# Norm roots as a power of minus one half on GpSimd instead of square roots on ScalarE

**Trace summary.** One profiled execution on the slowest core, in us unless ns is written; L12 is line 12 of the kernel. 1 busy time (PEld: TensorE's weight loads), 2 busy tenths in 40 slices (PEclk: granted clock), 3 DMA queues, 4 the chain that ended last, 5 costly groups with the idle time before them and its releaser, 6 DMA issues.

```text
span 1399.3 us, 22807 instructions
## 1 busy us (share of the span) xinstructions
PE 1240.8 (89%) x8528; PEld 591.6 (42%) x8548; DVE 741.4 (53%) x1503; ACT 955.2 (68%) x1428; POOL 438.8 (31%) x368
## 2 busy tenths in 40 slices
PE   5769988999789899799979989988989998969998
PEld 2336555565546466556512212212222222235665
DVE  2238887878669898878800123321330122057776
ACT  5214444434277787333389998999899999958885
POOL 4414554545044344575560000000000000034552
PEclk9889999999999999999989999999999999999999
DMA  9896889998210000013211111111000000000001
GB/s 253 137 124 122 129 147 143 130 135 125 31 42 1 1 1 1 1 60 112 85 33 41 44 39 30 31 31 31 23 24 23 24 24 23 1 1 8 26 30 61
DMA packets 74148, 81.45 MB, mean 58 GB/s; under 512 B 8368, under 2 KB 62256, under 8 KB 74032
## 3 DMA queue, kind: packets, MB, share of 16 engines
q1 hardware_dynamic: 74032, 79.93, 29.2%
HBM read 54.73 MB, written 25.17 MB: 57 GB/s over the span
## 4 chain that ended last, share of the span: by engine, by line
PE 32%; ACT 10%; issue 8%; POOL 4%; DVE 4%; another core or an unknown queue 1%; SPq 0%; DMA 0%; ACTq 0%; POOLq 0%; DVEq 0%
PE psum L1723 12%; ACT prob L1760 7%; PE psum L1711 6%; PE psum L1261 4%; POOL prob L1513 4%; PE psum L1231 3%; PE psum L1746 2%; PE psum L1732 1%; PE psum L1241 1%; DVE x L384 1%; PE psum L1739 1%; DVE oT L1779 1%; PE psum L979 1%; PE psum L1249 0%
## 5 line engine op out<-in xcount | busy, mean ns | idle before, releaser
L1760 ACT ACTIVATE prob<-psum 128x1024 f32<-128x1024 f32 x512 | 476.8, 1139 | 26.1 <-PE psum L1711 24.8
L1723 PE MATMUL psum<-prob,v_all 128*32 128x512 f32 x2048 | 279.0, 617 | 1.4 <-issue 1.4
L1711 PE MATMUL psum<-q_stack,k_stack 51*128 51x512 f16 x1024 | 177.3, 392 | 26.9 <-ACT prob L1760 13.1
L1358 POOL TENSOR_TENSOR hidden<-gate 128x512 f32<-128x512 f32 x64 | 75.1, 1173 | 272.0 <-ACT gate L1282 267.2
L1711 PEld LDWEIGHTS psum<-q_stack,k_stack 51*128 51x128 f16 x1024 | 39.6, 94 | 278.9 <-ACT prob L1760 257.5
L1779 DVE COPY oT<-psum 128x512 f32<-128x512 f32 x32 | 22.1, 692 | 228.2 <-PE psum L1723 228.2
L959 PE MATMUL psum<-xT,w_first 128*128 128x512 f16 x512 | 121.4, 382 | 9.5 <-ACT gate L1000 4.9
L1169 POOL TENSOR_TENSOR total<-total,square_h 128x512 f32<-128x512 f32 x56 | 81.8, 1461 | 127.3 <-ACT square_h L1020 118.2
L718 DVE TENSOR_TENSOR scored<-psum,decay 128x512 f32<-128x512 f32 x128 | 85.5, 683 | 28.5 <-PE psum L558 28.2
L460 POOL TENSOR_TENSOR tq_diff<-tq_mag,tq_raw 128x512 f32<-128x512 bf16 x8 | 9.3, 1166 | 277.3 <-DVE tq_mag L451 277.3
L525 PE MATMUL psum<-xT,w_qkvu 128*128 128x512 f32 x128 | 69.1, 671 | 9.5 <-DMA w_qkvu<-in_w_qkvu 9.4
(11 more groups left out here) (184 smaller groups left out, 2178.7 us busy)
## 6 DMA issues: line engine op xcount, KB each, us to landing
parts_dram<-parts SPq DMA_DIRECT2D x32, 384.0 KB, 3.8
q_stack<-parts_dram SPq DMA_DIRECT2D x96, 128.0 KB, 9.3
k_stack<-parts_dram SPq DMA_DIRECT2D x96, 128.0 KB, 10.0
parts_dram<-parts SPq DMA_DIRECT2D x32, 256.0 KB, 2.8
q_stack<-parts_dram SPq DMA_DIRECT2D x96, 64.0 KB, 2.1
k_stack<-parts_dram SPq DMA_DIRECT2D x96, 64.0 KB, 2.1
xT<-in_xT SPq DMA_DIRECT2D x8, 512.0 KB, 8.6
x<-in_x SPq DMA_DIRECT2D x4, 1024.0 KB, 12.1
```

Source lines behind the costliest of these rows:

```text
L1358: e.tensor_tensor(M.hidden[:, b % HRING, :], gate, gate, ALU.mult).then_inc(signals["re_h"], 1)
L1711: m = e.matmul(pairs[r][:, h * N:(h + 1) * N], A.k_stack[head_rows(h), s, pair, kb * P:(kb + 1) * P], A.q_stack[head_rows(h), s, pair, th ...
L1723: m = e.matmul(bank[OUT_BANK][j * HP:(j + 1) * HP, :], v_all[:, b * TB + kb, unit * HU + j, :], A.prob[:, n % 3 * 2 + j // 2, j % 2 * N:(j ...
L1760: e.activation(A.prob[:, buf, :], pairs[k % 3][:, :], ACT.Exp, scale=SCORE_SCALE).then_inc(signals["a_exp"], 1)
```

**Timings so far.**

| | before |
|---|---|
| time, median of 3 runs (lowest, highest) | 1405.56 us (1397.38, 1410.78) |
| profiled execution: its own time, its span | 1401.06 us, 1399.3 us |
| PE busy | 1240.8 us (89%) |
| ACT busy | 955.2 us (68%) |
| DVE busy | 741.4 us (53%) |
| POOL busy | 438.8 us (31%) |
| mean granted TensorE clock | 0.968 |

**Task.**

```python
def _layernorm(x, axis=-1, eps=1e-05):
    m = jnp.mean(x, axis=axis, keepdims=True)
    v = jnp.var(x, axis=axis, keepdims=True)
    return (x - m) / jnp.sqrt(v + eps)

# L0_attn: linear attention, 16 heads of 16, with decay; q and k through SiLU
o = o * jax.lax.rsqrt(jnp.mean(o * o, axis=-1, keepdims=True) + EPS)
o = u * o
return o @ W_out.T
# L0_ffn: ternary weights
h = jax.nn.silu(gate) * up
hn = rms_norm(h)            # xf * rsqrt(mean(xf * xf) + eps)
# L1_attn: rotary positions, softmax(q k / 4) v, 16 heads
# L1_ffn: ternary weights
h = jnp.square(jax.nn.relu(h))
hn = _rms_norm(h)

x = _layernorm(x + _L0_attn_ref(x, ...))
x = _layernorm(x + _L0_ffn_ref(x, ...))
x = _layernorm(x + _L1_attn_ref(x, ...))
x = _layernorm(x + _L1_ffn_ref(x, ...))
```

**Modification.** The 52 roots of the norms (28 of layer norms, 24 of RMS norms) leave ACT. For a layer norm Pool adds epsilon and raises to the power minus one half, which replaces ACT's root and DVE's reciprocal; for the first attention's RMS norm likewise. For the MLPs' RMS norms DVE scales and adds epsilon from PSUM, and Pool raises to the power. The two roots of the weight scaling in the gated MLP stay on ACT.

```diff
+        power = sb("minus_half", [P, TB], F32)        # filled with -0.5 by Pool
...
-        def ln_root(act, stage, slot, t0, n, slot_free):
-            act.wait_ge("ln_aggr", stage * NT + t0 + n)
-            act.wait_ge("ln_x", slot_free)
-            act.e.activation(std[:, slot, 0:n], mv[:, slot, 0:n, 1], ACT.Sqrt, bias=ln_eps[:, :], scale=1.0).then_inc(signals["ln_std"], 1)
+        def ln_root(pool, stage, group, slot, t0, n, slot_free):
+            pool.wait_ge("ln_aggr", stage * NT + t0 + n)
+            pool.wait_ge("ln_x", slot_free)
+            pool.e.tensor_scalar(std[:, slot, 0:n], mv[:, slot, 0:n, 1], LN_EPS, None, ALU.add).then_inc(signals["ln_std"], 1)
+            pool.wait_ge("ln_std", group + 1)
+            pool.e.tensor_tensor(rstd[:, slot, 0:n], std[:, slot, 0:n], power[:, 0:n], ALU.pow).then_inc(signals["ln_rstd"], 1)
 
         def ln_apply(dve, group, slot, t0, n):
             e = dve.e
-            dve.wait_ge("ln_std", group + 1)
-            e.reciprocal(rstd[:, slot, 0:n], std[:, slot, 0:n]).then_inc(signals["ln_rstd"], 1)
             dve.wait_ge("ln_rstd", group + 1)
...
# linear attention, the root of the RMS norm: ACT's and DVE's steps go, Pool's come
-                    e.activation(L.inv[:, s % 2, :], L.msq[:, s % 2, 0, :], ACT.Sqrt, bias=attn_eps[:, :], scale=1.0 / D).then_inc(signals["rms_root"], 1)
-                    e.reciprocal(L.inv[:, s % 2, :], L.inv[:, s % 2, :]).then_inc(signals["rms_inv"], 1)
+                elif kind == "root":
+                    s, = a
+                    pool.wait_ge("o_meansq", 3 * (s + 1))
+                    pool.wait_ge("y_added", GRP * (s - 1))
+                    e.tensor_scalar(L.msq[:, s % 2, 0, :], L.msq[:, s % 2, 0, :], 1.0 / D, ATTN_EPS, ALU.mult, ALU.add).then_inc(signals["rms_root"], 1)
+                    pool.wait_ge("rms_root", s + 1)
+                    e.tensor_tensor(L.inv[:, s % 2, :], L.msq[:, s % 2, 0, :], power[:, 0:GRP], ALU.pow).then_inc(signals["rms_inv"], 1)
...
# gated MLP (the ReLU MLP likewise): ACT's root becomes DVE's scaling and Pool's power
-                    e.activation(M.root[:, g % 2, :], bank[mlp_ring.bank("inverse", g)][:, 0:GRP], ACT.Sqrt,
-                                 bias=rms_eps[:, :], scale=1.0 / MLP).then_inc(signals["mi_root"], 1)
-                    e.reciprocal(M.inv[:, g % 2, :], M.root[:, g % 2, :]).then_inc(signals["mi_inv"], 1)
+                    e.tensor_scalar(M.root[:, g % 2, :], bank[mlp_ring.bank("inverse", g)][:, 0:GRP], 1.0 / MLP, rms_eps[:, :],
+                                    ALU.mult, ALU.add).then_inc(signals["mi_root"], 1)
...
+                    pool.wait_ge("mi_root", g + 1)
+                    pool.wait_ge("my_added", GRP * (g - 1))
+                    e.tensor_tensor(M.inv[:, g % 2, :], M.root[:, g % 2, :], power[:, 0:GRP], ALU.pow).then_inc(signals["mi_inv"], 1)
...
# rotary stage: the last layer norm of the gated MLP, in Pool's queue behind the product and the fill of tile 0
                         pool.wait_ge("rq_cos", t + 1)
                         e.memset(stack[t % 2 * QK_AT:t % 2 * QK_AT + MROWS], value).then_inc(signals["rows_set"], 1)
                         pool.wait_ge("rows_set", t + 1)
+                elif kind == "ln_before":
+                    ln_root(pool, 1, LN_GROUP[1] + SEGS - 1, (SEGS - 1) % 2, (SEGS - 1) * GRP, GRP, ln_free(1, SEGS - 1))
```

More of the change, by code:

```diff
@@ L229, in program @@
         group_ones = sb("group_ones", [P, P], BF16)
-        ln_eps = sb("ln_eps", [P, 1], F32)
-        attn_eps = sb("attn_eps", [P, 1], F32)
+        power = sb("minus_half", [P, TB], F32)
         x = sb("x", [P, NT, D], F32)
@@ L607, in linear_act @@
             e = act.e
-            act.wait_ge("eps_set", 2)
             act.wait_ge("const_in", 16)
@@ L727, in linear_dve @@
                     e.tensor_tensor(g, g, o, ALU.mult).then_inc(signals["o_gated"], 1)
-                    dve.wait_ge("rms_root", s - 1)
+                    dve.wait_ge("rms_inv", s - 1)
                     e.tensor_reduce(L.msq[:, z, unit, :], L.square[:, n % 2], AX_X, ALU.add).then_inc(signals["o_part"], 1)
@@ L740, in linear_dve @@
                     s, = a
-                    dve.wait_ge("rms_root", s + 1)
-                    e.reciprocal(L.inv[:, s % 2, :], L.inv[:, s % 2, :]).then_inc(signals["rms_inv"], 1)
                     dve.wait_ge("rms_inv", s + 1)
@@ L766, in linear_pool @@
             e = pool.e
-            for tile, value in ((ln_eps, LN_EPS), (attn_eps, ATTN_EPS)):
-                e.memset(tile[:, :], value).then_inc(signals["eps_set"], 1)
+            e.memset(power[:, :], -0.5).then_inc(signals["eps_set"], 1)
             for n, zeroed in enumerate((L.kv_next[:, :, :, :, :, :], L.kv_first[:, :, :, :, :])):
                 e.memset(zeroed, 0.0).then_inc(signals["zero_kv"], 1)
-            pool.wait_ge("eps_set", 2)
+            pool.wait_ge("eps_set", 1)
             pool.wait_ge("zero_kv", 2)
@@ L807, in linear_pool @@
                     e.tensor_tensor(out, out, L.kv_new[:, i % 2].rearrange("p k (h d) -> p k h d", d=HD), ALU.add).then_inc(signals["kv_set"], 1)
+                elif kind == "ln":
+                    s, = a
+                    ln_root(pool, 0, s, s % 2, s * GRP, GRP, ln_free(0, s))
+                elif kind == "root":
+                    s, = a
+                    pool.wait_ge("o_meansq", 3 * (s + 1))
[3 more added lines that the diff above has]
+                    e.tensor_tensor(L.inv[:, s % 2, :], L.msq[:, s % 2, 0, :], power[:, 0:GRP], ALU.pow).then_inc(signals["rms_inv"], 1)
                 elif kind == "quant":
@@ L984, in mlp_act @@
         def mlp_act(act):
-            e, M, stage = act.e, mlp[0], 1
+            e, M = act.e, mlp[0]
             for kind, *a in mlp_order.steps:
@@ L1000, in mlp_act @@
                     e.activation(M.gate[:, b % 3, :], mlp_bank(b, 0), ACT.Silu).then_inc(signals["mh_gate"], 1)
-                elif kind == "ln_before":
-                    ln_root(act, 0, (SEGS - 1) % 2, (SEGS - 1) * GRP, GRP, ln_free(0, SEGS - 1))
                 elif kind == "scale":
@@ L1020, in mlp_act @@
                     e.activation(out, h, ACT.Square).then_inc(signals["mh_sq_act"], 1)
[L1021 to L1025, removed]
-                    e.activation(M.root[:, g % 2, :], bank[mlp_ring.bank("inverse", g)][:, 0:GRP], ACT.Sqrt,
-                                 bias=rms_eps[:, :], scale=1.0 / MLP).then_inc(signals["mi_root"], 1)
-                elif kind == "ln":
-                    g, = a
-                    ln_root(act, stage, g % 2, g * GRP, GRP, ln_free(stage, g))
         def scale_dve(dve, phase):
@@ L1138, in mlp_dve @@
                     g, = a
-                    dve.wait_ge("mi_root", g + 1)
-                    e.reciprocal(M.inv[:, g % 2, :], M.root[:, g % 2, :]).then_inc(signals["mi_inv"], 1)
+                    dve.wait_ge("mi_sum", g + 1)
+                    if g >= 2:
+                        dve.wait_ge("mi_inv", g - 1)
+                    e.tensor_scalar(M.root[:, g % 2, :], bank[mlp_ring.bank("inverse", g)][:, 0:GRP], 1.0 / MLP, rms_eps[:, :],
+                                    ALU.mult, ALU.add).then_inc(signals["mi_root"], 1)
                 elif kind == "ln":
@@ L1159, in mlp_pool @@
                     scale_pool(pool, *a)
+                elif kind == "ln_before":
+                    ln_root(pool, 0, SEGS - 1, (SEGS - 1) % 2, (SEGS - 1) * GRP, GRP, ln_free(0, SEGS - 1))
+                elif kind == "inverse":
+                    g, = a
+                    pool.wait_ge("mi_root", g + 1)
+                    pool.wait_ge("my_added", GRP * (g - 1))
+                    e.tensor_tensor(M.inv[:, g % 2, :], M.root[:, g % 2, :], power[:, 0:GRP], ALU.pow).then_inc(signals["mi_inv"], 1)
+                elif kind == "ln":
+                    g, = a
+                    ln_root(pool, 1, LN_GROUP[1] + g, g % 2, g * GRP, GRP, ln_free(1, g))
                 elif kind == "split":
@@ L1285, in relu_act @@
                     e.activation(M.parts[:, g % SLOTS, 0, hb, :], M.gate[:, b % 3, :], ACT.Square).then_inc(signals["re_hi"], 1)
-                elif kind == "ln_before":
-                    ln_root(act, 2, (B - 1) % 2, (B - 1) * TB, TB, ln_free(2, B - 1))
                 elif kind == "split":
@@ L1297, in relu_act @@
                     e.activation(M.total[:, g % 2, :], bank[SQ_BANK], ACT.Copy).then_inc(signals["re_total"], 1)
[L1298 to L1307, removed]
         def relu_dve(dve):
@@ L1328, in relu_dve @@
                     g, = a
-                    dve.wait_ge("mi_root", SEGS + g + 1)
-                    e.reciprocal(M.inv[:, g % 2, :], M.root[:, g % 2, :]).then_inc(signals["mi_inv"], 1)
+                    dve.wait_ge("mi_sum", SEGS + g + 1)
+                    dve.wait_ge("mi_inv", SEGS + g - 1)
+                    e.tensor_scalar(M.root[:, g % 2, :], bank[relu_ring.bank("inverse", g)][:, 0:GRP], 1.0 / (MLP * HP), rms_eps[:, :],
```

(22 more changed lines are left out.)

**Effect.** Change in run time: +2.0%.

The changed kernel takes 1435.19 us, the median of 4 runs (1433.05 to 1437.14), against 1404.11 us for the kernel before in its 4 runs: a ratio of 1.0197, 95% interval 1.0166 to 1.0229. The ratio is estimated over the runs and is not the quotient of the two medians: by it the kernel is slower by some 28 us, by the medians by 31 us. The profiled execution took 1433.28 us, its span is 1431.5 us.

The account below looks back on a forecast made before the run. TensorE was taken to set the pace mostly, in the attention ScalarE with TensorE. Gains 9 + 3 + 3 + 1.3 less losses 3 and 2 made about 11 us, from 1405.56 to 1394 us, range 1382 to 1406.

Parts of the forecast that it names:

- The softmax attention gains 9 us, three times the two loads on the chain: Softmax attention: two table loads of 1.28 us each, root and hand-overs leave the chain, about 3 us in each of three batches.
- The rotary stage loses 3 us behind a fill on Pool, less what the applies shrink: Rotary stage: the root stands behind a 3.53 us fill on Pool; about 3 us lost, less shrinkage of VectorE's 7.58 us.
- A power takes under 1 us: Roots moved to Pool: no profile row showed a power there, so each was assumed to take under 1 us.
- The gated MLP gains 3 us, since TensorE waited 4.9 us for the gate: Gated MLP: eight pairs of table loads go, but TensorE waited only 4.9 us for the gate; 3 us gained.
- The last stage gains 1.3 us, and the hand-overs there and at the end lose 2: Last stage, the ReLU MLP: its first table load goes, 1.3 us gained; hand-overs there and at the very end lose 2 us.
- The linear stage gains 3 us: Linear attention: seven table reloads ahead of the SiLU go; TensorE is busy otherwise, so 3 us of their 9.0 count.
- Slower if DVE stalls 2 us at each of 16 roots in the linear and the last stage: 1420 us: Linear attention and last stage: slow or queued Pool powers stall VectorE; with rotary's 3 us, 1420 us; slower by over 1%: 0.08.

**Why the prediction was wrong.**

The prediction was 1394 us, 11 us faster; the kernel took 1435.19 us, 31 us slower by the medians (ratio 1.0197, interval 1.0166 to 1.0229).

The main cause is the order of Pool's queue in the two MLPs. In each group DVE scales the RMS mean, and only then does Pool make the RMS power (1.02 us) and behind it the layer norm's sum and power (0.23 and 1.04 us), although the layer norm's input was ready 1.9 us before the scaling. In the gated MLP DVE, in its own order, waited 2.47 us for that in six of the eight groups, and its four applies then ran beside Pool's backlog, 3.41 us instead of 1.38. In the ReLU MLP it hardly waited for the layer norm's factor, but its applies ran beside Pool's products in the same way, 3.54 us. With the layer norm's root put ahead of the RMS power, the same work, the kernel took 1419.1 us (ratio 1.0081, interval 1.0064 to 1.0097), 16 us less; with the all-reduces replaced by plain products, the same exchange took it from 1424.24 to 1405.81 us. In the gated MLP the exchange took away most of the wait and of the stretch (DVE's waits for the layer norms' factors 22.1 to 7.5 us, the applies 24.2 to 14.0), in the ReLU MLP the stretch alone (the waits for powers stayed at 16.5 and 16.7 us, the applies fell from 27.4 to 19.5).

Point by point:

- *The softmax attention gains 9 us, three times the two loads on the chain.* Right: 533.3 to 522.7 us, 10.6 gained, and TensorE's wait for the exponentials fell from 13.1 to 4.6 us.
- *The rotary stage loses 3 us behind a fill on Pool, less what the applies shrink.* Right in kind and nearly in size: DVE waited 8.69 us, the applies fell from 7.58 to 1.38 us, and the stage lost 2.0 us.
- *A power takes under 1 us.* A little over: 1.01 to 1.08 us for four columns. That alone was no large error.
- *The gated MLP gains 3 us, since TensorE waited 4.9 us for the gate.* This step failed: the stage lost 15.2 us. The sum counted what PE had waited for ACT, and charged nothing there for DVE's wait in its queue. TensorE's wait for DVE's product rose from 2.5 to 14.7 us, of which 8.0 us in one wait while Pool stood behind an all-reduce.
- *The last stage gains 1.3 us, and the hand-overs there and at the end lose 2.* Failed by size: it lost 15.1 us. There DVE waited 16.5 us for Pool's powers, where it had waited 6.7 us for ACT's roots, its applies took 27.4 us instead of 15.3, and Pool stood 16.0 us waiting for DVE's scaling ahead of its powers. The exchange of the two roots gave back 9.3 us of it.
- *The linear stage gains 3 us.* Failed: it was 10.5 us longer in the one profile, of which a single wait of PE, 8.2 us, came from Pool standing idle for 6.92 us behind an all-reduce, with the next root behind it. Before, the same kind of idleness (7.3 us behind the second all-reduce) was waited for by nobody. With the all-reduces replaced by plain products in both kernels the distance fell from 31 to 22.8 us by the medians, but by the ratios only by 3 us, which lies within the intervals; with the layer norm's root first as well it fell from a ratio of 1.0081 to 1.0027, some 7 us. So this is the second cause, and its size is open. TensorE also waited 28.8 us for the fetched keys instead of 23.9, for a reason that was not followed. Of the seven table loads that the sum counted there, six went. The stage's length also scattered by 7 us between profiles of the same code.
- *Slower if DVE stalls 2 us at each of 16 roots in the linear and the last stage: 1420 us.* The mechanism was in part the one that came: Pool's powers did stand behind other work, and the last stage did lose. But it needed no power of several microseconds, it struck the gated MLP, which the sentence had not, as hard as the last stage, and it brought the slowed applies. Its sum is off too: 16 times 2 us and 3 us against gains of 16.3 us make 1424 us, not 1420.

That DVE's applies slow down beside Pool is shown: with Pool held until they were done they took 1.38 us again, and the two MLPs took 4.4 and 4.5 us less, though the time, 1430.53 us (interval of the ratio 1.0146 to 1.0180), doesn't set that part apart with certainty. The Trainium skill, SBUF — State Buffer, section "Who interferes with whom", has DVE and GpSimd share one port pair: a `tensor_scalar` in a two-port mode and a GpSimd instruction exclude each other, and the later one blocks until the first is done. The trace fits it: one apply took 0.40 us by itself and up to 1.49 us beside Pool's sums, though no row shows in which mode it ran.

**What to carry to other kernels.**

Before a step is moved to another engine's queue, read what the receiver will be waiting for when the step's input is ready: a root that is ready early must not stand behind one whose input comes last, and exchanging the two here was worth 16 us. Price the engine that waits for the result, not only the one that is relieved: ACT lost 58 us of busy time, of which the attention gained 10.6 us, while DVE came to wait 58.3 us for Pool's layer norm factors where it had waited 19.5 us for ACT's roots. When a step is added behind a library step such as an all-reduce, look for the idle stretch behind it that nobody waited for so far: here it was 6.9 us.

**What the runs showed of the hardware.**

In the changed kernel's profile a power on Pool took 1.01 to 1.08 us on a tile of 128 x 4, by the means of its groups, and 1.67 us on 128 x 8, against 0.23 us for adding a constant to 128 x 4: some 0.16 us for each column, an estimate from the layer norms' powers, 1.04 and 1.67 us. An all-reduce across partitions, 0.38 us in the record, had Pool idle for 5.56 us ahead of it and 6.92 us behind it; with a plain product in its place (0.25 us) both stretches were gone:

```profile
357.64 0.25 POOL L466 TENSOR_SCALAR top_scale<-peak 128x1 f32<-128x1 f32 x1
357.97 0.23 POOL L375 TENSOR_SCALAR std<-mv 128x4 f32<-128x4 f32 x1
```

How the 12.9 us around the all-reduce divide between it and what comes before and after it is not shown.
